# Preparation steps on ScalarE and GpSimd, turned convolution taps, and a new order of the loop's four programs

## The chip, the cores and the metric

One core of a Trainium2 chip runs the kernel. The metric is the device time of one execution in microseconds; three runs of the kernel before gave 3437.45, 3444.44 and 3446.56 us (median 3444.44).

## The reference

Two residual layers on x of 4 x 1024 tokens with 256 features, each behind a layer norm with a per-batch scale and shift and in front of a per-batch gate. The first is a state-space layer (64 heads of 64, 128 states, chunks of 128 tokens), the second a mixture of 32 experts of which 8 at most are kept. Cut to what the change touches:

```python
h = _layernorm(x) * (1 + ca) + sa
zxbcdt = h @ W_in                          # z: 4096 columns, x B C: 4096 + 256, dt: 64
xbc = silu(causal_conv(xbc, conv_w, 4 taps) + conv_b)
dt = softplus(dt + dt_bias)
dA_cs = cumsum(dt * A)                     # within a chunk of 128
Y = einsum(C, B, exp(dA_cs_i - dA_cs_j) masked, dt * x)   # within the chunk
state = exp(dA_cs_last) * state + einsum(B, exp(dA_cs_last - dA_cs), dt * x)
Y = Y + einsum(C, state_before, exp(dA_cs)) + D * x
y = Y * silu(z);  y = y * rsqrt(mean(y * y)) * norm_w
x = x + ga * (y @ W_out)
x = x + gb * experts(layernorm(x) * (1 + cb) + sb)
```

## The kernel before

The program is written by hand for the five engines, each with its own list of instructions and semaphores between them. It has a start, a first stage (the state-space layer) and a second stage (the experts), which the change does not touch.

**Blocks, iterations, chunks.** The first stage works on eight blocks (`sc`, "super") of 512 tokens, two to a batch element. A block has eight iterations (`k`, of 512 of the 4096 inner features, that is eight heads), an iteration four chunks of 128 tokens (`n` = 4k + c). The place of a chunk in its block is `u`, 0 to 31. Blocks with an odd number continue a sequence: their first three columns of the convolution need the last three of the block before.

**One iteration.** TensorE makes four x tiles (`x_tile`, six matmuls of 128x512 each, L450 to L452) in one bank, `bp`, and four gate tiles (`z_tile`, the same lines), of which two use `bp` and two the bank `bs`. ScalarE takes an x tile out with the last tap and the bias (`tap`, L895); VectorE adds the other three taps from the bank (`conv`, L1293), and only then may the next x tile overwrite it. In odd blocks VectorE also adds the three edge columns (L1288), made by POOL in `edges` during the even block. For each chunk TensorE turns x (`turn_x`, L522), VectorE multiplies by dt (`turned`, L1224), TensorE makes the differences of the cumulative sums (`differences`, L536), ScalarE takes their exponential (`grown`, L911), VectorE multiplies by the masked product of B and C (`mixed`, L1234), TensorE forms the state's part (`state_out`, L552), which VectorE scales (`scaled_out`, L1245), and adds the chunk's part (`chunk_out`, L571); VectorE adds D x (`y_of`, L1273), POOL multiplies by the gate (`gated`, L1667), TensorE projects (`project`, L608). POOL makes `dtx_dec` (`decayed`, L1654) and decays the state (`scale_state`, L1641); TensorE makes the new part (`state_in`, L591, bank `bs`) and VectorE adds it (`state_sum`, L1259, L1262). Weights for the x and gate tiles of later iterations are split into a high part by ScalarE (`wx_high` L919, `wz_high` L928) and a low part by POOL (`low_x` L1603, `low_z` L1609). In the first block POOL also folds the norm weight into `wout` (`fold`, L1619), and stores of it go out for the later blocks. ScalarE squares the gated y (`square`), POOL sums the squares (`add_square`, L1683).

**Preparation of the next block.** The steps of `pro` (norm, h, dt, B, C, cumulative sums and their three bf16 parts) are spread over the chunks of the block before: `slot(n)` runs the ones due at `u`. On VectorE each step waits for its own end. The bank `bs` serves these steps, two gate tiles, and `state_in`. The results of the block's projection are normed by VectorE (`normed`, L1324) and added to x by POOL (`residual`, L1729).

**What sets the order.** The body of `for k in range(-3, NIT + 2)` in each of the four engines' programs, written out as a list of calls. The queue SP issues nearly all DMAs, in the order of its own loop over chunks.

```python
            def conv(k, i, tap):
                ...
                if tap == 0:
                    v.wait_ge(a_tap, GT * k + i + 1)
                    if sc % 2 == 1:
                        ...
                        v.tensor_tensor(at[:, 0:HALO], at[:, 0:HALO], edge_w[:, GT * g + i, :], ALU.add).then_inc(d_edge, 1)
                        v.wait_ge(d_edge, (k - NGRP * (sc + 1) // 2) * GT + i + 1)
                else:
                    v.wait_ge(d_cv, HALO * (GT * k + i) + tap)
                shift = tap + 1
                v.scalar_tensor_tensor(out=at[:, shift:SUP], in0=bp[:, 0:SUP - shift], scalar=cw[:, GT * g + i, HALO - shift:HALO - shift + 1],
                                       in1=at[:, shift:SUP], op0=ALU.mult, op1=ALU.add).then_inc(d_cv, 1)
```

## Time and profile before

| | us | |
|---|---|---|
| median of three runs | 3444.44 | 3437.45 to 3446.56 |
| the profiled execution | 3445.87 | its span 3444.0 us, mean granted clock 0.971 |
| TensorE (PE) busy | 3176.3 | 92% of the span |
| VectorE (DVE) busy | 2456.6 | 71% |
| GpSimd (POOL) busy | 1846.5 | 54% |
| ScalarE (ACT) busy | 1787.2 | 52% |
| chain that ended last | | PE 66%, DVE 21%, "issue" 6%, ACT 3%, POOL 3% |

The first stage's loop runs from about 60 to 2430 us, the second stage from about 2450 us to the end. Busy time of an engine is the union of its instructions' spans; a wait is the idle time before an instruction, and its releaser is the instruction that ended it. The granted clock is 1.00 where TensorE runs at 2.4 GHz and 0.5 where it runs at 1.2 GHz; a stretch's figure is the mean.

### The profile page before, as it was taken

The page shows a single profiled execution, that of the slowest core. Times are in us where ns is not written, and L with a number is a line of the kernel's source. Part 1 is how long each engine was busy: PE and PEld are TensorE (multiplying, and loading weights), DVE is VectorE, ACT ScalarE, POOL GpSimd, SP SyncE. Part 2 cuts the span into 40 slices and gives each one's busy share as a digit, 9 for nine tenths or more (in the row PEclk, how much of TensorE's full clock was granted, in tenths as well). Part 3 has the DMA queues.
Part 4 walks back from the last instruction along what each step waited for, and adds up shares of the span by engine and source line. Part 5 has one row for each costly group of instructions (what it writes and reads, how often), then busy time and mean ns, then how long its engine had stood idle before and what let it go on. Part 6 is the DMA issues. An engine that isn't in the chain of part 4 may idle for free.

```text
span 3444.0 us, 61332 instructions
## 1 busy us (share of the span) xinstructions
PE 3176.3 (92%) x21120; PEld 2616.9 (76%) x21120; DVE 2456.6 (71%) x5217; ACT 1787.2 (52%) x3068; POOL 1846.5 (54%) x1788
## 2 busy tenths in 40 slices
PE   5989998999999899999989989999589999999999
PEld 3666776776777677677767767777489999999999
DVE  5767787888778878778877877787466555555554
ACT  2555665666665566665556656656333333333332
POOL 1666665566665566666556766666653333233233
PEclk7999999999999999999999999999799999999999
DMA  2222222322222222222223223222300000000000
GB/s 80 83 70 84 86 67 69 92 75 76 71 86 80 69 76 82 69 75 83 78 72 89 66 57 86 82 82 69 142 8 7 14 8 14 8 14 7 8 14 7
DMA packets 204374, 206.99 MB, mean 60 GB/s; under 512 B 21760, under 2 KB 160704, under 8 KB 203296
## 3 DMA queue, kind: packets, MB, share of 16 engines
q1 hardware_dynamic: 204064, 202.95, 20.2%
q8 instruction: 184, 3.01, 0.4%
q14 instruction: 126, 1.03, 0.1%
HBM read 187.69 MB, written 15.20 MB: 59 GB/s over the span
## 4 chain that ended last, share of the span: by engine, by line
PE 66%; DVE 21%; issue 6%; ACT 3%; POOL 3%; SPq 0%; DMA 0%; DVEq 0%; ACTq 0%; POOLq 0%
PE bank L608 7%; PE bank L450 7%; PE bank L770 6%; PE bank L771 6%; PE bank L772 6%; PE bank L452 6%; PE bank L451 6%; PE bank L571 5%; DVE x_t L1293 5%; PE bank L591 4%; PE bank L552 3%; PE bank L522 3%; PE bank L536 2%; DVE x_t L1288 1%; DVE x_t L1273 1%
## 5 line engine op out<-in xcount | busy, mean ns | idle before, releaser
L1667 POOL TENSOR_TENSOR z_t<-z_t,x_t 128x512 f32<-128x512 f32 x256 | 331.8, 1296 | 610.0 <-DVE x_t L1273 610.0
L1778 POOL TENSOR_TENSOR hid_lo<-hid,hid_hi 128x256 fp32r<-128x256 f32 x384 | 284.1, 740 | 638.9 <-ACT hid_hi L1031 638.8
L1293 DVE SCALAR_TENSOR_TENSOR x_t<-bank,cw,x_t 128x511 f32<-128x511 f32 (+2 forms) x768 | 573.2, 746 | 59.2 <-ACT x_t L895 43.8
L608 PE MATMUL bank<-wout,z_t 128*128 128x256 f32 x2048 | 492.0, 384 | 2.8 <-POOL z_t L1667 2.8
L608 PEld LDWEIGHTS bank<-wout,z_t 128*128 128x128 f32 x2048 | 389.2, 193 | 93.2 <-issue 33.8
L1041 ACT ACTIVATE hid<-bank 128x256 f32<-128x256 f32 x384 | 147.1, 383 | 596.4 <-PE bank L772 596.2
L770 PE MATMUL bank<-h_hi,wgu_hi 128*128 128x256 f32 x1536 | 442.9, 288 | 9.8 <-issue 9.8
L771 PE MATMUL bank<-h_lo,wgu_hi 128*128 128x256 f32 x1536 | 436.9, 284 | 0.0
L772 PE MATMUL bank<-h_hi,wgu_lo 128*128 128x256 f32 x1536 | 435.4, 283 | 0.0
L911 ACT ACTIVATE bank<-bank 128x512 f32<-128x512 f32 x512 | 280.1, 580 | 278.0 <-PE bank L536 276.5
L1511 DVE TENSOR_TENSOR hid<-hid,bank 128x256 f32<-128x256 f32 x384 | 161.6, 421 | 357.0 <-PE bank L772 307.1
L1224 DVE TENSOR_TENSOR dtx<-bank,dt 128x512 f32<-128x512 f32 x256 | 176.1, 688 | 299.6 <-PE bank L522 278.9
L1234 DVE TENSOR_TENSOR mix<-bank,gram 128x512 f32<-128x512 f32 x512 | 351.2, 686 | 45.0 <-ACT bank L911 43.1
L571 PEld LDWEIGHTS bank<-mix,dtx 128*64 128x64 f32 x4096 | 222.3, 137 | 176.2 <-issue 176.2
L571 PE MATMUL bank<-mix,dtx 128*64 128x128 f32 x4096 | 283.5, 281 | 58.9 <-DVE bank L1245 58.5
L1683 POOL TENSOR_TENSOR sq_acc<-sq_acc,sq_tile 128x512 f32<-128x512 f32 x248 | 317.9, 1282 | 0.7
L1273 DVE SCALAR_TENSOR_TENSOR x_t<-x_t,dcol,bank 128x128 f32<-128x128 f32 x1024 | 286.4, 343 | 32.4 <-PE bank L571 30.0
L770 PEld LDWEIGHTS bank<-h_hi,wgu_hi 128*128 128x128 f32 x1536 | 296.8, 193 | 10.7 <-issue 10.7
L1641 POOL TENSOR_TENSOR state<-state,decays 128x512 f32<-128x512 f32 x192 | 202.7, 1056 | 186.4 <-PE bank L552 186.3
L771 PEld LDWEIGHTS bank<-h_lo,wgu_hi 128*128 128x128 f32 x1536 | 297.2, 193 | 0.0
L772 PEld LDWEIGHTS bank<-h_hi,wgu_lo 128*128 128x128 f32 x1536 | 296.9, 193 | 0.1
L895 ACT ACTIVATE x_t<-bank,cb,cw 128x512 f32<-128x512 f32 x256 | 198.3, 775 | 158.8 <-PE bank L452 158.8
(212 smaller groups left out, 7749.0 us busy)
## 6 DMA issues: line engine op xcount, KB each, us to landing
grow<-exp_cs SPq DMA_DIRECT2D x448, 128.0 KB, 3.6
wx_raw<-in_w_in SPq DMA_DIRECT2D x64, 512.0 KB, 4.3
wz_raw<-in_w_in SPq DMA_DIRECT2D x64, 512.0 KB, 4.1
wout<-w_out_norm SPq DMA_DIRECT2D x56, 512.0 KB, 3.4
wgu_raw<-in_wgu SPq DMA_DIRECT2D x4, 1536.0 KB, 14.7
x_ln<-in_x SPq DMA_DIRECT2D x8, 512.0 KB, 4.7
wout<-in_w_out SPq DMA_DIRECT2D x8, 512.0 KB, 3.7
rows_m<-cs_parts SPq DMA_DIRECT2D x256, 6.0 KB
```

The lines of the kernel that those rows point to most:

```text
L571: mm = pe.matmul(bi[HD * a:HD * (a + 1), i * P:(i + 1) * P], dtx[:, n % 2, h * HD:(h + 1) * HD], mix[:, n % 2, h // 4, (h % 4) * P:(h % 4 ...
L608: mm = pe.matmul(bacc[c // 2][:, (c % 2) * DM:(c % 2 + 1) * DM], z_t[:, k % 2, i, c * P:(c + 1) * P], wout[:, k % 2, i, :], start=(g == 0 ...
L770: pe.matmul(out, w_h, x_h, start=start, stop=False, **kw)
L771: pe.matmul(out, w_h, x_l, start=False, stop=False, **kw)
L772: return pe.matmul(out, w_l, x_h, start=False, stop=stop, **kw)
L911: act.activation(bu[q][:, :], bu[q][:, :], ACT.Exp).then_inc(a_ex, 1)
L1234: v.tensor_tensor(four(mix[:, n % 2, q, :]), four(bu[q][:, :]), gram[:, sc % 2, c * P:(c + 1) * P].unsqueeze(1).to_broadcast([P, 4, P]), A ...
L1273: ins = v.scalar_tensor_tensor(out=at, in0=at, scalar=dcol[:, m:m + 1], in1=bi[:, i * P:(i + 1) * P], op0=ALU.mult, op1=ALU.add)
L1293: v.scalar_tensor_tensor(out=at[:, shift:SUP], in0=bp[:, 0:SUP - shift], scalar=cw[:, GT * g + i, HALO - shift:HALO - shift + 1], in1=at[: ...
L1667: pool.tensor_tensor(z_t[:, k % 2, :, at], z_t[:, k % 2, :, at], x_t[:, k % 2, :, at], ALU.mult).then_inc(p_gate, 1)
L1683: pool.tensor_tensor(acc, acc, sq_tile[:, j % 2, :], ALU.add).then_inc(p_sq, 1)
L1778: pool.tensor_tensor(hid_lo[:, m % HIDS, :], hid[:, m % 3, :], hid_hi[:, m % HIDS, :].bitcast(F32), ALU.subtract).then_inc(ff_lo, 1)
```

## The change

**Steps that move to another engine.** From VectorE to POOL: the normalisation of x (`xh0` to `xh3`). From VectorE to ScalarE: h (`h0`, `h1`, now a scaled and biased read of the bank, and `hh` reads the bank again in place of h), `u`, the copies `cs`, `hi`, `pa0`, `lg0`, `mid`, `pa1` and the two parts' transposes `t0`, `t1`. The waits follow (`dve_pro` becomes `act_pro` or `pool_pro`). The steps' due chunks move a little: `pt1` and `t1` from u = 22 to 24, `ct`/`ecs` to 25, `bt` to 26.

**Taps turned.** The convolution's taps from the bank come in the order of shifts 3, 2, 1 in place of 1, 2, 3. Shift 3 does not touch the first three columns, so the edge addition of odd blocks follows the first tap, and the second tap waits for it.

**Other work moved.** `normed` from u = 8, 9, 11, 14 to 6, 8, 18, 22; `residual` from 18 to 24; SP's `store_mid` from 20 to 25, `store_parts` from 24 to 25, `store_ecs` from 26 to 27.

**The loops' order.** All four bodies are written anew; TensorE's changes least. Cut to the core:

```diff
-                now = {9: ["hh0"], 10: ["hh1"], 12: ["ex", "rawb", "tb"], 13: ["rawc", "tc"], 21: ["decays"], 24: ["ecs"], 25: ["bt"]}
+                now = {8: ["h0", "hh0"], 9: ["h1", "hh1"], 12: ["ex", "u", "rawb", "tb"], 13: ["rawc", "tc"], 18: ["cs", "hi", "pa0"],
+                       20: ["lg0", "mid", "pa1"], 21: ["decays"], 22: ["t0"], 24: ["t1"], 25: ["ecs"], 26: ["bt"]}
...
+                    dst = h32[:, k, :] if len(name) == 2 else h_hi[:, sc % 2, k, :]
+                    inc(act.activation(dst, bs[:, :], ACT.Identity, bias=sa_t[:, k, b:b + 1], scale=ca_t[:, k, b:b + 1]))
...
                 if tap == 0:
                     v.wait_ge(a_tap, GT * k + i + 1)
-                    if sc % 2 == 1:
-                        if i == 0:
-                            v.wait_ge(p_edge, k - NGRP * (sc + 1) // 2 + 1)
-                        v.tensor_tensor(at[:, 0:HALO], at[:, 0:HALO], edge_w[:, GT * g + i, :], ALU.add).then_inc(d_edge, 1)
-                        v.wait_ge(d_edge, (k - NGRP * (sc + 1) // 2) * GT + i + 1)
                 else:
                     v.wait_ge(d_cv, HALO * (GT * k + i) + tap)
-                shift = tap + 1
+                    if tap == 1 and sc % 2 == 1:
+                        v.wait_ge(d_edge, (k - NGRP * (sc + 1) // 2) * GT + i + 1)
+                shift = HALO - tap
...
+                if tap == 0 and sc % 2 == 1:
+                    if i == 0:
+                        v.wait_ge(p_edge, k - NGRP * (sc + 1) // 2 + 1)
+                    v.tensor_tensor(at[:, 0:HALO], at[:, 0:HALO], edge_w[:, GT * g + i, :], ALU.add).then_inc(d_edge, 1)
...
+                    pool.tensor_scalar(x_ln[:, c, :], x_ln[:, c, :], mv[:, c, 0:1], rstd[:, c:c + 1], ALU.subtract,
+                                       ALU.mult).then_inc(p_pro, 1)
...
-                if u == 18 and sc > 0:
+                if u == 24 and sc > 0:
                     residual(sc - 1)
-                now = {9: ["hl0"], 10: ["hl1"], 16: ["l0", "l1", "l2"]}
+                now = {5: ["xh0", "xh1"], 6: ["xh2", "xh3"], 9: ["hl0"], 10: ["hl1"], 16: ["l0", "l1", "l2"]}
```

Three places show what the new order moves. First POOL in the first block, around the fold of `wout` (`wx_lo` is the low part of the x weights, `edge_w` and `edge_p` the edge products, `sq_acc` the sum of squares). Before:

```order
L1683 TENSOR_TENSOR sq_acc<-sq_acc,sq_tile 128x512
L1603 TENSOR_TENSOR wx_lo<-wx_raw,wx_hi 128x1024
L1698 TENSOR_TENSOR edge_w<-edge,cw 128x12
L1699 TENSOR_TENSOR edge_p<-edge,cw 128x4x2
L1700 TENSOR_TENSOR edge_p<-edge,cw 128x4
L1702 TENSOR_TENSOR edge_w<-edge_w,edge_p 128x4x2
L1704 TENSOR_TENSOR edge_w<-edge_w,edge_p 128x4
L1619 TENSOR_SCALAR wout<-wout,nw 128x256 x4
L1654 TENSOR_TENSOR dtx_dec<-dtx,decays 128x512 x2
```

Now:

```order
L1650 TENSOR_TENSOR state<-state,decays 128x512
L1612 TENSOR_TENSOR wx_lo<-wx_raw,wx_hi 128x1024
L1707 TENSOR_TENSOR edge_w<-edge,cw 128x12
L1708 TENSOR_TENSOR edge_p<-edge,cw 128x4x2
L1709 TENSOR_TENSOR edge_p<-edge,cw 128x4
L1711 TENSOR_TENSOR edge_w<-edge_w,edge_p 128x4x2
L1713 TENSOR_TENSOR edge_w<-edge_w,edge_p 128x4
L1628 TENSOR_SCALAR wout<-wout,nw 128x256 x4
L1586 TENSOR_SCALAR x_ln<-x_ln,mv,rstd 128x256 x2
L1676 TENSOR_TENSOR z_t<-z_t,x_t 128x4x128
L1663 TENSOR_TENSOR dtx_dec<-dtx,decays 128x512
L1692 TENSOR_TENSOR sq_acc<-sq_acc,sq_tile 128x512
```

The group from `wx_lo` to the fold keeps its inner order, but a gated product (and here two of the normalisation's instructions, which are new on POOL) comes between it and the first `dtx_dec`. What lets the group start is `wx_hi` on ScalarE, in the second place: a plain iteration from the x tiles' silu (L934, now L971) to the gate tiles' (L942, now L979). Before:

```order
L934 ACT_TABLE_LOAD
L934 ACTIVATE x_t<-x_t 128x512 x3
L905 ACTIVATE sq_tile<-z_t 128x512
L942 ACTIVATE z_t<-bank 128x512 x2
L919 ACTIVATE wx_hi<-wx_raw 128x1024
L942 ACTIVATE z_t<-bank 128x512 x2
L911 ACT_TABLE_LOAD
L911 ACTIVATE bank<-bank 128x512 x2
L905 ACTIVATE sq_tile<-z_t 128x512
L894 ACTIVATE edge<-bank 128x3
L895 ACTIVATE x_t<-bank,cb,cw 128x512
L928 ACTIVATE wz_hi<-wz_raw 128x1024
```

Now:

```order
L956 ACTIVATE wx_hi<-wx_raw 128x1024
L948 ACT_TABLE_LOAD
L948 ACTIVATE bank<-bank 128x512 x2
L971 ACT_TABLE_LOAD
L971 ACTIVATE x_t<-x_t 128x512
L979 ACTIVATE z_t<-bank 128x512 x2
L942 ACTIVATE sq_tile<-z_t 128x512
L979 ACTIVATE z_t<-bank 128x512 x2
L948 ACT_TABLE_LOAD
L948 ACTIVATE bank<-bank 128x512
L965 ACTIVATE wz_hi<-wz_raw 128x1024
L948 ACTIVATE bank<-bank 128x512
```

`wx_hi` moved from between the gate tiles to ahead of them, `wz_hi` from behind the first x tile's tap (L895) to between the two exponentials (L948) ahead of it. The third place is VectorE in the fifth iteration of an odd block (u = 18 and 19), between the D x additions (L1273, now L1276) and the scaled product (L1245, now L1248) that `chunk_out` waits for. Before:

```order
L1234 TENSOR_TENSOR mix<-bank,gram 128x512
L1147 COPY cs<-bank 128x256
L1154 CAST cs_hi<-cs 128x256
L1158 CAST parts<-cs_hi 128x32x8
L1288 TENSOR_TENSOR x_t<-x_t,edge_w 128x3
L1293 SCALAR_TENSOR_TENSOR x_t<-bank,cw,x_t 128x511
L1293 SCALAR_TENSOR_TENSOR x_t<-bank,cw,x_t 128x510
L1245 TENSOR_TENSOR bank<-grow,bank 128x512
L1160 TENSOR_TENSOR cs_r<-cs,cs_hi 128x256
L1162 CAST cs_mid<-cs_r 128x256
L1164 CAST parts<-cs_mid 128x32x8
L1166 TENSOR_TENSOR parts<-cs_r,cs_mid 128x32x8
```

Now:

```order
L1276 SCALAR_TENSOR_TENSOR x_t<-x_t,dcol,bank 128x128 x4
L1327 SCALAR_TENSOR_TENSOR x_mid_sb<-x_mid_sb,rms,ga_row 128x256
L1237 TENSOR_TENSOR mix<-bank,gram 128x512
L1293 SCALAR_TENSOR_TENSOR x_t<-bank,cw,x_t 128x509
L1298 TENSOR_TENSOR x_t<-x_t,edge_w 128x3
L1248 TENSOR_TENSOR bank<-grow,bank 128x512
L1173 TENSOR_TENSOR cs_r<-cs,cs_hi 128x256
L1237 TENSOR_TENSOR mix<-bank,gram 128x512
L1293 SCALAR_TENSOR_TENSOR x_t<-bank,cw,x_t 128x510
L1293 SCALAR_TENSOR_TENSOR x_t<-bank,cw,x_t 128x511
```

The copies to `cs`, `cs_hi` and `parts` have left VectorE, the edge addition stands behind one tap instead of ahead of it, one tap stands ahead of the scaled product instead of two, and both mixed products of the chunk (L1237) now come in this place.

## Rows read from the trace of the kernel before

**Rows 1.** Stretches: us; busy us (instructions) of PE, PEld, DVE, ACT, POOL; PEclk, DMA share, GB/s.

```profile
118.50:399.30 280.80, 254.45 (x1463) 189.62 (x1461) 199.14 (x369) 158.04 (x248) 188.05 (x186) 0.94 0.27 78
731.10:986.60 255.50, 243.18 (x1471) 185.69 (x1469) 203.36 (x374) 158.63 (x249) 169.19 (x162) 0.98 0.26 74
434.30:471.00 36.70, 33.65 (x217) 26.46 (x215) 30.40 (x57) 21.30 (x31) 22.23 (x18) 1.00 0.26 75
1095.00:1137.10 42.10, 36.60 (x214) 27.19 (x215) 34.75 (x63) 24.01 (x36) 21.83 (x16) 0.97 0.30 82
1137.10:1181.20 44.10, 37.56 (x217) 28.89 (x217) 33.36 (x63) 23.88 (x35) 25.43 (x20) 0.93 0.20 58
1428.50:1470.10 41.60, 36.15 (x211) 27.20 (x211) 32.10 (x59) 24.07 (x39) 27.52 (x26) 0.95 0.20 60
1506.30:1539.50 33.20, 33.20 (x211) 25.67 (x209) 24.57 (x48) 22.76 (x38) 22.70 (x22) 1.00 0.31 83
2370.70:2405.50 34.80, 32.96 (x209) 25.47 (x207) 26.92 (x52) 21.29 (x31) 20.87 (x16) 1.00 0.17 48
```

**Rows 2.** Groups by line, PE, 118.5 to 399.3: xcount | busy, mean | idle before, releaser.

```profile
L591 PE MATMUL bank<-dtx_dec,b_n 128*128 128x512 f32 x56 | 35.4, 718 | 19.3 <-POOL dtx_dec L1654 19.3
```

**Rows 3.** Timeline of POOL and PE, first block: start, us, what, [idle before <-releaser].

```profile
289.69 2.38 POOL L1603 TENSOR_TENSOR wx_lo<-wx_raw,wx_hi 128x1024 fp32r<-128x1024 f32 x1
...
293.10 3.62 POOL L1619 TENSOR_SCALAR wout<-wout,nw 128x256 f32<-128x256 f32 x4
296.68 2.04 POOL L1654 TENSOR_TENSOR dtx_dec<-dtx,decays 128x512 f32<-128x512 f32 x2
...
297.78 1.50 PE L591 MATMUL bank<-dtx_dec,b_n 128*128 128x512 f32 x2 [2.76 <-POOL dtx_dec L1654]
```

**Rows 4.** Timeline of PE from the last x tile's end, an even block.

```profile
1501.30 1.05 PE L552 MATMUL bank<-c_tt,state 128*128 128x128 f32 x8
...
1514.39 0.60 PE L522 MATMUL bank<-ident_sb,x_t 128*128 128x128 f32 x4
1516.21 1.02 PE L591 MATMUL bank<-dtx_dec,b_n 128*128 128x512 f32 x2
```

**Rows 5.** Timeline of DVE, POOL and PE, fifth iteration of an odd block.

```profile
1173.16 1.24 DVE L1158 CAST parts<-cs_hi 128x256 f32<-128x256 bf16 x1
1174.43 2.19 DVE L1288 TENSOR_TENSOR x_t<-x_t,edge_w 128x3 f32<-128x3 f32 x1
...
1174.20 2.39 POOL L1729 TENSOR_TENSOR x_mid_sb<-x_mid_sb,x_res 128x1024 f32<-128x1024 f32 x1
...
1178.93 1.92 PE L571 MATMUL bank<-mix,dtx 128*64 128x128 f32 x16 [3.59 <-DVE bank L1245]
```

**Rows 6.** Timeline of ACT, a plain odd iteration, after the gate tiles.

```profile
2379.82 1.07 ACT L911 ACTIVATE bank<-bank 128x512 f32<-128x512 f32 x2
...
2381.73 0.78 ACT L895 ACTIVATE x_t<-bank,cb,cw 128x512 f32<-128x512 f32 x1 [0.31 <-PE bank L452]
2382.41 1.05 ACT L928 ACTIVATE wz_hi<-wz_raw 128x1024 fp32r<-128x1024 f32 x1
```

**Rows 7.** Timeline of POOL, DVE and PE, a plain odd iteration.

```profile
2395.43 2.37 POOL L1609 TENSOR_TENSOR wz_lo<-wz_raw,wz_hi 128x1024 fp32r<-128x1024 f32 x1
2399.64 1.27 POOL L1667 TENSOR_TENSOR z_t<-z_t,x_t 128x512 f32<-128x512 f32 x1 [1.85 <-DVE x_t L1273]
2400.88 1.26 POOL L1683 TENSOR_TENSOR sq_acc<-sq_acc,sq_tile 128x512 f32<-128x512 f32 x1
...
2400.91 1.25 DVE L1288 TENSOR_TENSOR x_t<-x_t,edge_w 128x3 f32<-128x3 f32 x1 [0.75 <-ACT x_t L895]
...
2404.47 1.09 PE L571 MATMUL bank<-mix,dtx 128*64 128x128 f32 x16 [1.36 <-DVE bank L1245]
```

**Rows 8.** Groups by line, DVE, 120 to 2430.

```profile
L1098 DVE TENSOR_SCALAR x_ln<-x_ln,mv,rstd 128x256 f32<-128x256 f32 x28 | 27.7, 989 | 0.5
```

**Rows 9.** Timeline of DVE, fourth iteration of an odd block.

```profile
1133.87 2.32 DVE L1131 SCALAR_TENSOR_TENSOR c_tt<-raw_bc,cw,c_tt 128x512 f32<-128x512 f32 x3
```

More of the change, by code:

```diff
@@ L231, in pool_pro @@
             return p_pro, sc * len(POOL_STEPS) + POOL_STEPS.index(name) + 1
+        by_group = lambda ap: ap.rearrange("p (q h) -> p q h", h=GH)
+        part = lambda a: parts[:, :, :, a, :].rearrange("p c g h -> p (c g) h")
         def heads_bc(table, c, g):
@@ L704, in _ @@
                     gate_rows()
-            for k in range(-3, NIT + 2):
+            for k in range(-3, NIT + 1):
                 n = CH * k
-                state_in(n)
-                project(n - 1)
-                differences(n + 2)
-                slot_end(n)
-                state_out(n + 1)
-                x_tile(k + 1, 1)
-                project(n)
-                state_in(n + 1)
                 chunk_out(n + 1)
+                slot_end(n + 1)
                 differences(n + 3)
-                slot_end(n + 1)
+                turn_x(n + 3)
                 x_tile(k + 1, 2)
@@ L721, in _ @@
                 state_in(n + 2)
-                turn_x(n + 3)
                 project(n + 1)
@@ L740, in _ @@
                 differences(n + 5)
+                state_in(n + 4)
+                x_tile(k + 2, 0)
+                project(n + 3)
+                slot_end(n + 4)
+                differences(n + 6)
+                state_out(n + 5)
                 turn_x(n + 6)
-                x_tile(k + 2, 0)
+                x_tile(k + 2, 1)
+                state_in(n + 5)
+                project(n + 4)
             sum_squares(NSUP - 1)
@@ L978, in _ @@
                 n = CH * k
+                silu_z(k, 0)
+                silu_z(k, 1)
+                square(k - 1, 0)
+                silu_z(k, 2)
+                silu_z(k, 3)
+                silu_bc(k - 1)
+                grown(n + 1, 0)
+                wz_high(k + 1)
+                outs(k, 0)
+                grown(n + 1, 1)
+                tap(k + 1, 0)
+                square(k - 1, 1)
+                grown(n + 2, 0)
+                slot(n)
+                grown(n + 2, 1)
+                square(k - 1, 2)
                 tap(k + 1, 1)
```

232 lines of the change are left out of this document (109 added, 123 removed), and 3 rows, old and new, of the table now.

## The prediction

> **What bounds the kernel now.** Start with the shares of busy time in the table above: TensorE 92% of the span, VectorE 71%. They are averages, so the next view is the table of stretches, cut where an iteration of the first stage's loop (64 iterations, eight to a block of 512 tokens) begins its gate tiles [rows 1]. A plain iteration of a block with an even number takes 33.20 us and TensorE is busy for all of it: nothing but TensorE sets its length. A plain iteration of an odd block takes 34.80 us with 32.96 us busy. The iterations that carry much of the preparation of the next block are longer by far: 42.10 us (the fourth of a block), 44.10 and 41.60 us (the fifth, odd and even). The granted clock in the fifth is 0.93 and 0.95, so part of the extra is TensorE at 1.2 GHz after it had stood idle. And seven iterations of the first block take 280.80 us where the same seven of the third block, which computes the same, take 255.50 us. So what can be gained in this stage is the idle time in these three places; the expert stage behind it runs unchanged code and is priced at nothing.
>
> Who ends the idle time is in the groups and the timeline. In the first block it is `state_in` (L591), which waits for POOL's `dtx_dec`: 19.3 us over the seven [rows 2], 2.76 us at a time [rows 3], and the granted clock over them is 0.94 against 0.98 in the third block. `dtx_dec` stands in POOL's order behind `wx_lo` (2.38 us) and the fold of the norm weight into `wout` (3.62 us). In the fifth iteration it is `chunk_out` (L571), 3.59 us, for VectorE's scaled product (L1245) [rows 5]: ahead of it VectorE copied `parts` for 1.24 us and then needed 2.19 us for the addition of three edge columns. That addition is tiny; it ended at 1176.62, 0.03 us behind POOL's 2.39 us residual addition, which had started just before it. The plain odd iteration shows the same on a small scale: the edge addition took 1.25 us and ended with POOL's 1.26 us `sq_acc`, and `chunk_out` waited 1.36 us [rows 7].
>
> **The change part by part.** *1. First block.* `wx_high` moves ahead of the gate tiles and with it POOL's `wx_lo` and the fold. From the end of an iteration's last x tile POOL's path to `dtx_dec` is now: tap 0.78, `wx_hi` 1.05 (as the equal-sized `wz_hi`) [rows 6], `wx_lo` 2.38, the edge products 1.0 (the gap between `wx_lo` and the fold), fold 3.62 and `dtx_dec` 1.02 [rows 3], with a gated product of 1.27 [rows 7] before the last: 11.1 us. TensorE gets from that tile's end (start of `state_out`, 1501.30) to `state_in` (1516.21) in 14.9 us, less the 1.8 us from 1514.39 on, since the turn and the x tile there now come behind it: 13.1 us [rows 4]. The fold is covered with 2 us to spare; a gated product that comes 2 us late would uncover it, and the wait would be back. Bounds: nothing, and the whole 25.3 us between the two stretches in [rows 1]. I take **-20**, the visible idle time and little of the clock.
>
> *2. The fifth iteration of seven blocks.* VectorE loses the copies `cs`, `cs_hi`, `parts` (two of three) and `cs_mid`; the residual addition moves to another iteration, so the edge addition no longer waits for it. 1.24 + 2.19 us [rows 5] and one tap of some 0.75 leave the path to `chunk_out`; about 0.3 us of the addition stays, and a normed product, `cs_r` and a mixed product (some 0.5, 0.4 and 0.7) come in ahead of the same `chunk_out`: its 3.59 us shrink by 2.2 or so; I take 2.1. Clock: 0.93 of 44.10 us is 3.1 us lost; half of it comes back. Against that, `wz_high` (1.05 us) now stands between the two exponentials ahead of the tap of x tile 0, and x tile 1 waits for the convolution behind that tap: about half of it shows, +0.5. The new ScalarE copies run while TensorE works on x tile 3; they delay its tap by half a us at most, and that is inside the +0.5. The sum is -2.1 - 1.5 + 0.5 = **-3.1 each, -22** over seven. Bounds per block: +1 and -9.3 (44.10 less a plain 34.80).
>
> *3. Edge addition behind the first tap, in 25 plain iterations of odd blocks.* Taps 2, 1, 0 instead of 0, 1, 2 cover the same columns, so their time is the same; the addition and its wait leave the start of the chain. The 1.84 us of idle time (34.80 less 32.96) would go, were the addition not still dependent on POOL. For x tile 0 it now meets `wz_lo`: counted from the end of `wz_hi`, an exponential of 0.54 (half of 1.07), the tap of 0.78 [rows 6] and one convolution tap of some 0.75 let the addition ask after 2.1 us; POOL, done with a gated product and `dtx_dec`, starts the 2.37 us `wz_lo` [rows 7] after some 1.3 us and ends after 3.7. The addition waits about 1.5 us, TensorE has 0.3 us of other work left there, so x tile 1 waits 1.2 us. Gain 1.84, loss 1.2 and a little: **-0.5 each, -12.5**. Bounds: -1.6 each (the even iteration's 33.20), and +1.0 each.
>
> *4. Normalisation on POOL.* Four instructions of 0.989 us [rows 8] leave VectorE in the second iteration (36.70 us, against 34.80 plain), four on POOL come in. POOL has room: in a plain iteration it is busy for 20.87 of 34.80 us. **-4** over seven blocks; bounds 0 and -13 (7 x 1.9). The row for the price on POOL is the fold's instruction, the same operation on the same shape: four in 3.62 us [rows 3], 0.9 each. The Trainium skill (GPSIMD Engine Reference, section Performance versus the Vector engine) puts an elementwise instruction on GpSimd at about twice VectorE's time; by that the four would take an estimated 7.8 us, each pair would hold the gated product behind it by 2 us more, and the sum below would be about -40 in place of -53. The row decides here.
>
> *5. The fourth iteration* (42.10 us) keeps its VectorE work: denominators, reciprocal, filter taps for B and C. The three taps for C, 2.32 us [rows 9], now stand ahead of the mixed product that `chunk_out` waits for, where they were behind its last input; a normed product leaves, and the taps for B now run beside TensorE's projection for C. **+0.5 each, +3.5**; bounds -3 and +3 each.
>
> *6. The rest.* ScalarE takes some 6 us per block more (two extra reads of a bank for h at 0.78 as a tap, copies of 256 and 512 columns); it is busy for 21.29 of 34.80 us, so this hides, except in the start, where h, its rounded copy and the next turn are in a row: **+1.5** once. SP now waits in one step for the residual, then stores `x_mid` and the parts; the loads queued behind it (rows and growth factors of two chunks ahead) are needed more than an x tile later: 0.
>
> Sum: -20 - 22 - 12.5 - 4 + 3.5 + 1.5 = -53.5. From the profiled execution's 3445.87 us that is 3392.4; the median of the three runs is 1.4 us below the profiled one, so **3391 us**.
>
> **The rivals.**
> *A. The edge addition starves TensorE* (slower). If x tile 1 waits not 1.2 but some 2.8 us in odd plain iterations, as `state_in` did [rows 3], the clock drops each time. A drop costs 1.6 us: the first block's 0.94 against 0.98 is 11 us over seven. Then each of 25 iterations loses 1 us of wait and 1.6 us of clock instead of gaining 0.5: +77 on the sum, **3468**. For it: both edge rows end with a POOL instruction, and POOL's longest instruction is now there. Against: the 1.36 us wait of [rows 7] left the clock at 1.00, and TensorE's order gives half a us. [...] The Trainium skill (SBUF — State Buffer, section SBUF: two separate sides) has this as a rule: a VectorE instruction with two SBUF inputs and a GpSimd instruction lock a shared port pair, and the later one waits for all of the other. The two edge rows agree. Chance 0.10.
> *B. Only the fold.* Part 1 comes, and the searched order trades one wait for another elsewhere: **3424**. For it: VectorE's chain from tile to tile is unchanged in length, and `wz_high` and the C taps now stand where they can hurt. 0.15.
> *C. The fold stays in the way*, as a load or a gated product comes late: the change doesn't do there what its order says; -33: **3411**. 0.07.
> *D. Nearly all idle time goes*: plain odd iterations at 33.2 (-40), -25 in the first block, -5 for each fifth, -10 for the second: about -110, **3335**. 0.08.
>
> **How the numbers follow.** My forecast (3365 to 3410) has 0.53; the 0.07 left is for small mishaps that end at no change. What can be told from no change here is about 0.3%, 10 us. Faster by more: forecast, C, D and most of B, 0.79. Within: 0.10. Slower: rival A and a little, 0.11. The range takes in D's neighbourhood and the unfavourable ends of parts 2 and 3 and reaches from 3345 to 3450; outside lie most of A and a part of D.
>
> **What would show it.** Right: `state_in` no longer ended by `dtx_dec` and the first block's seven iterations near 260 us; the fifth iterations below 41 us; odd plain ones at 34.3 with idle time before x tile 1 and edge additions of about 1.5 us that end with `wz_lo`; fourth ones about as long as now. Wrong: a first block as long as now (part 1), odd plain iterations above 35.5 with a clock below 1 (rival A) or at 33.2 (part 3 too small).

## The result, and the profile after

The changed kernel takes 3425.37 us (median of four runs, 3420.28 to 3428.37), the kernel before, on the same chip, 3443.43 (four runs, 3437.45 to 3446.56): a ratio of 0.9944, 95% interval 0.9931 to 0.9958. That is 18 us faster where 53 were forecast, above the 3365 to 3410 of the forecast and within 2 us of rival B's 3424. The profiled execution took 3428.37 us with a span of 3426.5, so its 17.5 us less of span are what the places below have to add up to.

The table of stretches first, cut where an iteration begins its gate tiles, as in [rows 1]: the first block's iterations two to eight, then the first five iterations of an odd block, an even block's fifth and seventh, and a plain odd one of the last block (us; busy us (instructions) of PE, PEld, DVE, ACT, POOL; PEclk, DMA share, GB/s).

```profile
121.10:376.60 255.50, 240.03 (x1440) 185.20 (x1461) 193.99 (x353) 163.35 (x260) 194.79 (x187) 0.98 0.30 86
967.30:1004.90 37.60, 32.88 (x205) 25.57 (x207) 32.29 (x62) 22.73 (x33) 20.92 (x16) 1.00 0.30 86
1004.90:1041.90 37.00, 35.17 (x212) 27.63 (x215) 27.36 (x53) 21.07 (x31) 25.04 (x21) 0.95 0.26 73
1041.90:1081.30 39.40, 35.56 (x228) 28.57 (x231) 30.45 (x55) 24.71 (x35) 25.82 (x20) 0.98 0.26 74
1081.30:1125.50 44.20, 38.07 (x213) 28.57 (x214) 36.25 (x60) 24.94 (x37) 21.77 (x16) 0.92 0.24 73
1125.50:1167.00 41.50, 36.10 (x216) 28.23 (x217) 30.96 (x57) 24.97 (x38) 23.22 (x19) 0.95 0.23 65
1416.60:1455.70 39.10, 34.74 (x209) 26.71 (x211) 29.94 (x53) 24.63 (x42) 25.34 (x25) 0.98 0.21 62
1490.30:1523.90 33.60, 33.34 (x212) 26.16 (x213) 24.80 (x48) 23.04 (x38) 25.09 (x23) 1.00 0.35 98
2356.70:2391.20 34.50, 32.58 (x205) 25.53 (x207) 26.89 (x52) 20.56 (x30) 20.85 (x16) 1.00 0.22 63
```

The first block fell from 280.8 to 255.5 us, the fifth iterations from 44.1 and 41.6 to 41.5 and 39.1. But the odd third and fourth iterations grew (36.7 and 42.1 before [rows 1]), and so did the odd first one, which took 35.0 before:

```profile
986.60:1021.60 35.00, 32.95 (x208) 25.45 (x207) 29.75 (x62) 22.24 (x33) 20.88 (x16) 1.00 0.31 92
1058.30:1095.00 36.70, 35.82 (x232) 28.10 (x231) 30.59 (x60) 21.99 (x33) 23.74 (x18) 1.00 0.26 74
```

(both lines are of the kernel before.) Added up over the seven blocks behind the first, and by the place in the block, after less before:

| place | us |
|---|---|
| start and very first iteration | +2.5 |
| first block, seven iterations | -25.3 |
| first iterations | +6.5 |
| second | -1.2 |
| third | +12.8 |
| fourth | +11.7 |
| fifth | -15.5 |
| sixth | -5.9 |
| seventh, eighth | +0.1 |
| last iteration, experts, end | -3.2 |
| sum | -17.5 |

So all of the gain is the first block's. Behind it the fifth and sixth iterations gave 21.4 us, and the first, third and fourth took 30.9 back. Who holds TensorE now? Groups of PE by line, 120 to 2430 us: xcount, busy and mean, then the idle time before them with its releasers.

```profile
L595 PE MATMUL bank<-dtx_dec,b_n 128*128 128x512 f32 x440 | 224.9, 593 | 1.4 <-ACT z_t L979 1.4
L454 PE MATMUL bank<-h_hi,wx_hi 128*128 128x512 f32 x496 | 238.4, 481 | 43.1 <-DVE x_t L1293 41.4
L540 PE MATMUL bank<-rows_m,cols_m 128*128 128x512 bf16 x314 | 111.2, 383 | 100.3 <-DVE mix L1237 81.3 <-issue 14.4
```

`state_in` (L595) lost its 19.3 us [rows 2]. The new wait is `differences` (L540; a part of its records is missing here, hence the count), 81.3 us behind `mixed`; the same line of the kernel before, in the same view:

```profile
L536 PE MATMUL bank<-rows_m,cols_m 128*128 128x512 bf16 x502 | 152.5, 384 | 4.2 <-DVE mix L1234 4.2
```

What makes `mixed` late is seen in the timeline of POOL, DVE and PE in an odd third iteration (start, us, what, idle before):

```profile
1075.84 2.35 POOL L1612 TENSOR_TENSOR wx_lo<-wx_raw,wx_hi 128x1024 fp32r<-128x1024 f32 x1 [2.68 <-ACT wx_hi L956]
1076.17 2.29 DVE L1134 SCALAR_TENSOR_TENSOR dt_abs<-dt_raw 128x256 f32<-128x256 f32 x1
...
1078.63 0.69 DVE L1237 TENSOR_TENSOR mix<-bank,gram 128x512 f32<-128x512 f32 x1
...
1079.38 0.39 PE L540 MATMUL bank<-rows_m,cols_m 128*128 128x512 bf16 x1 [2.77 <-DVE mix L1237]
```

Read it upwards. TensorE (the last line) waits 2.77 us for a mixed product, which stands in VectorE's new order behind the preparation's `slot`; there `dt_abs`, started 0.33 us behind POOL's `wx_lo`, ends 0.27 us behind it. In the end of an odd first iteration the instruction that is caught is an edge addition:

```profile
999.78 2.34 POOL L1612 TENSOR_TENSOR wx_lo<-wx_raw,wx_hi 128x1024 fp32r<-128x1024 f32 x1 [1.07 <-ACT wx_hi L956]
1000.03 2.11 DVE L1298 TENSOR_TENSOR x_t<-x_t,edge_w 128x3 f32<-128x3 f32 x1
1002.06 0.68 DVE L1248 TENSOR_TENSOR bank<-grow,bank 128x512 f32<-128x512 f32 x1
1002.66 0.68 DVE L1237 TENSOR_TENSOR mix<-bank,gram 128x512 f32<-128x512 f32 x1
...
1003.40 0.39 PE L540 MATMUL bank<-rows_m,cols_m 128*128 128x512 bf16 x1 [2.64 <-DVE mix L1237]
```

Call an instruction of VectorE caught when it ends only just behind a POOL instruction that was under way as it began. By groups of VectorE's lines over 120 to 2430 us, three kinds lose most by it, each with two operands in SBUF: the edge addition, `dt_abs` and `cs_r` (in the kernel before 529, 628 and 419 ns in the mean). The normed product (477 to 1411 ns) and the taps for B and C (739 to 1676 ns) are caught at times too.

```profile
L1298 DVE TENSOR_TENSOR x_t<-x_t,edge_w 128x3 f32<-128x3 f32 x128 | 88.6, 692 | 0.0
L1134 DVE SCALAR_TENSOR_TENSOR dt_abs<-dt_raw 128x256 f32<-128x256 f32 x7 | 16.6, 2373 | 0.0
L1173 DVE TENSOR_TENSOR cs_r<-cs,cs_hi 128x256 f32<-128x256 f32 x7 | 16.3, 2324 | 0.0
```

The collision that was foretold is there too, at x tile 0's edge addition (end of `wz_lo` 981.83, of the addition 981.84, and TensorE's wait for x tile 1):

```profile
979.45 2.38 POOL L1618 TENSOR_TENSOR wz_lo<-wz_raw,wz_hi 128x1024 fp32r<-128x1024 f32 x1
...
980.38 1.46 DVE L1298 TENSOR_TENSOR x_t<-x_t,edge_w 128x3 f32<-128x3 f32 x1
...
983.53 0.50 PE L454 MATMUL bank<-h_hi,wx_hi 128*128 128x512 f32 x1 [1.32 <-DVE x_t L1293]
```

And the four normalisations on POOL, priced at 0.9 us each:

```profile
L1586 POOL TENSOR_SCALAR x_ln<-x_ln,mv,rstd 128x256 f32<-128x256 f32 x28 | 34.0, 1221 | 0.0
```

### The profile page after: what moved, and what is told of

Its sections match the earlier page's. It is cut to its first block, busy times and chain, and to the rows that moved or that the text cites. A ratio compares the mean times of both kernels' runs of the same rounds, so it can differ in the third digit from the quotient of the medians.

```text
span 3426.5 us, 61195 instructions
## 1 busy us (share of the span) xinstructions
PE 3150.4 (92%) x20928; PEld 2623.6 (77%) x21120; DVE 2411.5 (70%) x5097; ACT 1832.4 (53%) x3156; POOL 1894.3 (55%) x1820
## 4 chain that ended last, share of the span: by engine, by line
PE 69%; DVE 18%; issue 6%; ACT 5%; POOL 2%; DMA 0%; SPq 0%; DVEq 0%; ACTq 0%; POOLq 0%
PE bank L612 7%; PE bank L454 7%; PE bank L575 7%; PE bank L456 6%; PE bank L455 6%; PE bank L774 6%; PE bank L775 6%; PE bank L776 6%; DVE x_t L1293 5%; PE bank L595 4%; PE bank L556 3%; PE bank L526 2%; PE bank L540 2%; DVE x_t L1298 2%; ACT x_t L932 2%
## 5 line engine op out<-in xcount | busy, mean ns | idle before, releaser
L1293 DVE SCALAR_TENSOR_TENSOR x_t<-bank,cw,x_t 128x509 f32<-128x509 f32 (+2 forms) x768 | 572.1, 745 | 151.1 <-ACT x_t L932 138.9
L612 PE MATMUL bank<-wout,z_t 128*128 128x256 f32 x2048 | 486.9, 380 | 3.7 <-POOL z_t L1676 2.8
L612 PEld LDWEIGHTS bank<-wout,z_t 128*128 128x128 f32 x2048 | 385.9, 190 | 130.5 <-issue 74.2
L948 ACT ACTIVATE bank<-bank 128x512 f32<-128x512 f32 x512 | 288.7, 583 | 359.3 <-remote 245.5
L1237 DVE TENSOR_TENSOR mix<-bank,gram 128x512 f32<-128x512 f32 x512 | 340.9, 684 | 24.6 <-ACT bank L948 22.4
L1663 POOL TENSOR_TENSOR dtx_dec<-dtx,decays 128x512 f32<-128x512 f32 x224 | 233.6, 1043 | 196.8 <-DVE dtx L1227 196.6
L1276 DVE SCALAR_TENSOR_TENSOR x_t<-x_t,dcol,bank 128x128 f32<-128x128 f32 x1024 | 286.9, 343 | 48.0 <-PE bank L575 45.6
L454 PE MATMUL bank<-h_hi,wx_hi 128*128 128x512 f32 x512 | 247.9, 484 | 55.3 <-DVE x_t L1293 53.7
```

Of the source, the lines that this page charges most:

```text
L454: pe.matmul(out, w_h[:, k, at], x_h[:, k, :], start=(k == 0), stop=False)
L612: mm = pe.matmul(bacc[c // 2][:, (c % 2) * DM:(c % 2 + 1) * DM], z_t[:, k % 2, i, c * P:(c + 1) * P], wout[:, k % 2, i, :], start=(g == 0 ...
L948: act.activation(bu[q][:, :], bu[q][:, :], ACT.Exp).then_inc(a_ex, 1)
L1237: v.tensor_tensor(four(mix[:, n % 2, q, :]), four(bu[q][:, :]), gram[:, sc % 2, c * P:(c + 1) * P].unsqueeze(1).to_broadcast([P, 4, P]), A ...
L1276: ins = v.scalar_tensor_tensor(out=at, in0=at, scalar=dcol[:, m:m + 1], in1=bi[:, i * P:(i + 1) * P], op0=ALU.mult, op1=ALU.add)
```

## The experiments

The theory behind the result: the fold gains what the first block shows, steps and taps little besides, and the rest of the new order takes time back in two ways, by a place of the mixed products behind other work, and by VectorE instructions that meet POOL's two long subtractions. The first rival: the moved steps themselves cost time. The second: they carry all of the gain outside the fold. Each time below is a median of four runs or more; ratios are to the kernel before in the same session.

**1. The fold alone**, in the kernel before:

```diff
                 edges(k + 1)
-                if k > -1:
-                    fold(k + 1)
                 decayed(n + 4)
                 decayed(n + 5)
+                if k > -1:
+                    fold(k + 1)
```

> The kernel before with one move on POOL: the fold of wout goes behind the two dtx_dec that state_in waits for. Theory (the change's gain is the fold's cover in the first block and nothing else): state_in's 19.3 us of idle time go, the first block's seven iterations fall from 280.8 to 255-260 us, the whole to 3420-3425 us, as much as the changed kernel. Rival (the fold's wait is only replaced by the next one in the block): 3437 or more.

3418.48 us, 0.9921 (0.9905 to 0.9938): two moved lines give as much as the whole change or a little more (the two intervals overlap). The seven iterations:

```profile
121.30:374.10 252.80, 241.91 (x1462) 183.51 (x1460) 199.55 (x368) 157.94 (x248) 188.07 (x186) 0.99 0.31 87
```

**2. `wz_lo` later** in the changed kernel, away from x tile 0's edge addition:

```diff
                 decayed(n + 3)
+                low_z(k + 1)
                 slot(n + 1)
...
                 decayed(n + 5)
-                low_z(k + 2)
                 add_square(k, 0)
```

> The changed kernel with low_z (2.37 us on POOL) moved from where x tile 0's edge addition meets it to behind decayed(n+3) of the next iteration. Theory (the lock on POOL's instruction holds the edge addition): edge additions of about 1.5 us fall to 0.2-0.6, x tile 1's wait of 1.3 us goes, plain odd iterations 34.5 to 33.3, the whole 25 to 35 us below the changed kernel, 3390-3400. Rival (the convolution's chain is late for another reason, or gated products are delayed by low_z's new place): plain odd iterations stay within 0.3 of 34.5, 3415-3430.

3422.82 us, 0.9932 (0.9915 to 0.9949): not to be told from the changed kernel. The theory's half about x tile 1 held: its wait went (L454 from 43.1 to 14.4 us of idle time in the view by groups, and the last block's seven iterations from 242.9 to 234.9 us). But the gated product now stands behind `wz_lo`, as the rival had it, and the projection (L612) waits for it, 1.9 to 2.2 us in each second iteration of the six blocks between the first and the last:

```profile
L612 PE MATMUL bank<-wout,z_t 128*128 128x256 f32 x2024 | 485.7, 383 | 16.9 <-POOL z_t L1676 16.2
L454 PE MATMUL bank<-h_hi,wx_hi 128*128 128x512 f32 x496 | 238.9, 482 | 14.4 <-DVE x_t L1293 12.7
```

In the mean the even second iterations grew from 33.4 to 36.9 us and the odd fourth ones from 44.3 to 46.0. One wait had taken the place of another.

**3. The mixed products first**, in VectorE's loop of the changed kernel:

```diff
                 y_of(n + 2)
-                slot(n + 2)
                 mixed(n + 3, 0)
+                mixed(n + 3, 1)
+                slot(n + 2)
                 conv(k + 1, 3, 0)
                 scaled_out(n + 3)
                 slot(n + 3)
-                mixed(n + 3, 1)
```

> The changed kernel with VectorE's two mixed products of chunk n+3 ahead of slot(n+2), the first tap of x tile 3 and slot(n+3). Theory (differences(n+4) waits for these products because the new order put them behind the preparation steps): the idle time before differences of 2.2 to 5.0 us in the first, third, fourth and fifth iterations goes; chunk_out then waits for the scaled product by about half as long; 2 us less in each such iteration, 40 to 50 us in all, 3375-3390. Rival (the same wait comes back in full at chunk_out or the next x tile): 3415-3425.

3392.83 us, 0.9848 (0.9831 to 0.9864), 32 us below the changed kernel and 3 us above the theory's band. The wait of `differences` is all but gone:

```profile
L540 PE MATMUL bank<-rows_m,cols_m 128*128 128x512 bf16 x502 | 151.6, 381 | 8.7 <-DVE mix L1237 8.6
```

**4. The edge addition from the bank.** It stays in its place with its three columns, but its second operand is the bank `bp` (so it adds another product than the reference's):

```diff
-                    v.tensor_tensor(at[:, 0:HALO], at[:, 0:HALO], edge_w[:, GT * g + i, :], ALU.add).then_inc(d_edge, 1)
+                    v.scalar_tensor_tensor(out=at[:, 0:HALO], in0=bp[:, 0:HALO], scalar=cw[:, GT * g + i, 0:1],
+                                           in1=at[:, 0:HALO], op0=ALU.mult, op1=ALU.add).then_inc(d_edge, 1)
```

> The changed kernel with the edge addition of odd blocks replaced by an instruction of the same three columns that takes the bank in place of edge_w (the three columns then hold another sum: that part of the result is left out). Theory (the addition's time is the wait for POOL, not work): all 128 take about 0.15 us; plain odd iterations 34.5 to about 33, the odd blocks' first, third and fourth iterations 1 to 2 us shorter, the whole 45 to 70 us less than the changed kernel, 3355-3380. Rival (it is work or the semaphore that costs): the instruction stays above 0.4 us and the whole above 3410.

3373.92 us, 0.9798 (0.9781 to 0.9814): 51 us below the changed kernel. The view of one line gives count and least, median and greatest duration in ns; the first row is the changed kernel's, the second this run's:

```profile
L1298 DVE TENSOR_TENSOR x_t<-x_t,edge_w x128: 151/519/2111, 354.6 to 2388.3; 128x3 f32<-128x3 f32 x128
```

```profile
L1298 DVE SCALAR_TENSOR_TENSOR x_t<-bank,cw,x_t x128: 206/211/218, 353.8 to 2335.2; 128x3 f32<-128x3 f32 x128
```

**5. The steps in the old order.** The changed kernel with the bodies of the four loops (fold included) as they were before; the diff is the loops, undone. Everything else of the change stays: the steps, the taps, and the later `normed`, `residual` and stores.

> The moved preparation steps and the turned taps of the changed kernel, but the four loops in the order of the kernel before (fold too where it was). Theory (the new order costs what steps and fold give): differences have no idle time behind mixed in the odd blocks' first and third iterations, the first block stays at 280 us, and the time is 3425 to 3440 us, as the taps and steps are worth 5 to 20 us by themselves. Rival 1 (the moved steps themselves cost: normalisation on POOL and copies on ScalarE delay gated products and tiles): 3448 to 3465 us, with odd blocks longer than 299 us. Rival 2 (the steps carry the whole of the gain outside the fold): under 3420 us.

3393.28 us, 0.9853 (0.9837 to 0.987). The second rival held, which thought more of the steps than the theory did: steps and taps (with the other moved work) are worth 51 us, without the fold. The stretches: first block (not helped, 277.3), an odd block's third and fifth iterations, an even fifth.

```profile
120.50:397.80 277.30, 249.40 (x1441) 187.97 (x1460) 188.92 (x354) 163.91 (x260) 192.78 (x190) 0.95 0.27 79
1038.20:1074.00 35.80, 34.99 (x230) 28.15 (x231) 26.09 (x55) 23.35 (x34) 24.06 (x19) 1.00 0.26 76
1116.90:1158.00 41.10, 35.99 (x214) 27.84 (x217) 30.99 (x58) 25.06 (x38) 23.32 (x19) 0.96 0.21 60
831.80:868.30 36.50, 34.12 (x207) 26.04 (x210) 28.45 (x54) 25.63 (x43) 25.28 (x25) 1.00 0.21 63
```

This even fifth iteration has 5.1 us less than in [rows 1] (the other two 3.5 and 4.9), and its granted clock is 1.00 in place of 0.95.

**6. Only the taps turned**, in the kernel before (the hunk of `conv` in the diff above, nothing else).

> The kernel before with nothing but the taps turned and the edge addition behind the first tap. Theory as in the prediction's part 3: some 0.4 us less in each of 25 plain odd iterations and the like in the seven others, 3428 to 3438 us, edge additions at 0.35 to 0.5 us in the mean. Rival 1 (the edge additions meet a POOL instruction at the new place as well): 3441 to 3450 us, mean still 0.5 to 0.7 us. Rival 2 (the columns of the taps count, since the first tap behind the edge is now a shorter one): under 3425 us.

3438.2 us, 0.9979 (0.997 to 0.9989): 6 us, with edge additions of 467 ns in the mean (529 before). The theory's sign, and 0.2 us above its band: the plain iterations of the last block fell from 34.8 to 33.7, but the odd third and fourth ones grew, to 38.4 and 43.4.

**7. The edge addition in columns**, in the changed kernel; the sum is the reference's:

```diff
-                    v.tensor_tensor(at[:, 0:HALO], at[:, 0:HALO], edge_w[:, GT * g + i, :], ALU.add).then_inc(d_edge, 1)
+                    for h in range(HALO):
+                        ins = v.tensor_scalar(at[:, h:h + 1], at[:, h:h + 1], edge_w[:, GT * g + i, h:h + 1], None, ALU.add)
+                    ins.then_inc(d_edge, 1)
```

> The changed kernel with the same result, its edge addition written as three additions of one column each, with the edge's column as a scalar operand, so that each has one tensor of SBUF as operand and not two. Theory (the edge addition is long because VectorE waits for POOL while both want the same port for a second SBUF operand): each column takes 60 to 200 ns, never over 0.5 us, and the time falls as it did with the bank as operand, to 3373 to 3388 us. Rival 1 (any small SBUF operation of VectorE waits for POOL in this place): columns of up to 2.4 us, 3415 to 3435 us. Rival 2 (three instructions cost more than the waits): 3390 to 3412 us with columns near 0.2 us.

3386.88 us, 0.983 (0.9814 to 0.9847). The three take 0.61 us together, hardly less than the one in the mean, and still 38 us went, as none is ever long:

```profile
L1299 DVE TENSOR_SCALAR x_t<-x_t,edge_w x384: 194/203/208, 352.7 to 2347.5; 128x1 f32<-128x1 f32 x192
```

**8. Both repairs**, 3 and 7 together.

> The changed kernel with the mixed products ahead of slot (as in the run before) and the edge additions as three columns. Theory (two separate costs, -32 and up to -51 us): if they add in full 3342 us, with the share that comes back at the x tiles 3350 to 3366 us, faster than every version so far. Rival 1 (both take away the same idle time, since a long edge addition is what delayed the mixed products): 3368 to 3380 us. Rival 2 (the columns wait for POOL as the one addition did): 3388 to 3400 us.

3359.56 us, 0.9755 (0.9739 to 0.9772): 66 us below the changed kernel, of 32 + 38 by themselves. They are two costs that nearly add, as the theory had it.

**9 and 10. Steps and fold in the old order**, without and with the columns: run 5 with run 1's edit, then with run 7's.

> Moved steps and turned taps with the loops in the order of the kernel before, and only the fold moved behind the two decayed products, as in the first run. Theory (steps and taps -51, fold -26, two separate places): first block's seven iterations near 255 us and 3365 to 3372 us, 55 us below the changed kernel, which has both and a new order besides: so that much is what the rest of the new order costs. Rival (fold and steps share their gain in the first block, or the fold in its new place delays a gated product): 3380 to 3393 us.

> The kernel of the run before with the edge additions as three columns. Theory (what the edge addition costs is the meeting with POOL, and in the old order of VectorE it is met as well, mean 396 ns with the longest over 1 us): 10 to 20 us below the run before, 3348 to 3360 us. Rival (three instructions of 0.2 us each cost more than the one of 0.4 us in the mean, since the old order meets POOL seldom): equal or up to 10 us above the run before. If it is below 3356 us it beats the repaired new order (3359.6).

3366.89 us, 0.9785 (0.9769 to 0.9802), and 3373.37, 0.9795 (0.9777 to 0.9813). Steps and fold add to the us (51 + 26 = 77): the rest of the new order costs the changed kernel 58 us. The columns bring nothing in the old order (here the theory missed and its rival held), where the median edge addition takes 185 ns (run 5): the repair is worth something only where the meeting happens at a bad place.

**11. Normalisation back on VectorE**, in run 5 (the four `xh` steps in VectorE's list and slots as before).

> Moved steps and turned taps in the loops of the kernel before (the run at 3393 us), but the four normalisation instructions of a block back on VectorE. It measures part 4 of the prediction (-4 us) by itself. If part 4 is right the time is 3394 to 3400 us. Rival 1 (POOL is the better place by far, since VectorE's chain sets the second and third iterations): 3405 to 3420 us, with the second and third odd iterations back at 36 to 37 us. Rival 2 (POOL is slower at it and holds gated products): under 3390 us, with the wait of the projection for the gated product in the second iteration (0.8 to 1.2 us) gone.

3396.49 us, 0.9867 (0.9851 to 0.9884), against run 5's 0.9853 (0.9837 to 0.987): 3 us, which the intervals don't tell from nothing. By place, the second iterations of the six blocks between the first and the last are 3.9 us longer together (0.8 each odd one, 0.5 each even one), which is part 4's size; the whole time neither bears it out nor refutes it.

**12. POOL's loop in its old order**, fold behind the decayed products, the other three loops new.

> The changed kernel with POOL's loop alone in its order of before (fold behind the two decayed products), the other three loops new. Theory (the long edge additions of the changed kernel come from VectorE's new order meeting wx_lo and wz_lo in POOL's new order, the waits for the mixed products from VectorE's order alone): the edge additions fall from 692 ns to 400 to 550 ns in the mean, the differences still wait 2 to 4 us for the mixed products in the first, third, fourth and fifth iterations, and the time is 3400 to 3420 us. Rival 1 (POOL's order does not matter): 3422 to 3430 us. Rival 2 (the old order of POOL does not fit the new one of TensorE: gated and decayed products come late): 3435 us and more.

4067.81 us, 1.1813 (1.1793 to 1.1833): rival 2's time, by far. The edge additions fell to 227 ns, below the theory's band, but the iterations take 44 to 53 us. Three of its longest waits (waiting line, what it waited for; us in total, times, longest):

```profile
ACT sq_tile L942 <- POOL sq_acc L1692: 822.8, 137, 10.6
DVE x_t L1293 <- ACT x_t L932: 736.9, 210, 8.9
PE bank L540 <- DVE mix L1237: 277.8, 65, 7.8
```

In the changed kernel the first two are 38.2 and 125.8 us. ScalarE's `square` has two buffers, and before it fills one POOL must have added what it held. In POOL's old order that addition (`add_square`) comes late for ScalarE's new one, and the taps behind `square` in ScalarE's list, for which VectorE waits, come late with it. So what this trace shows is a late `add_square` more than the gated and decayed products that rival 2 named; no run moved `add_square` alone. One old loop does not fit three new ones.

**13 and 14. `dt_abs` one step earlier**, in the changed kernel and in run 8:

```diff
-                10: ("raw", "raw"), 11: ("abs", "edge"), 12: ("zz", "zz"),
+                10: ("raw", "abs"), 11: ("edge", "edge"), 12: ("zz", "zz"),
```

> The changed kernel with dt_abs (128x256, two operands in SBUF) one step earlier, in the place where it stood in the kernel before. Theory (dt_abs meets wx_lo, 2.37 us against 0.63 us, and the mixed product behind it comes late by that): dt_abs back at 0.6 to 0.8 us, third iterations 37.0 to 38.0 us odd and 35.5 to 36.3 us even where they are 39.3 and 37.4, and seven times 1.4 to 2 us in all: 3411 to 3417 us. Rival 1 (dt_abs now delays the other mixed product or the tap, or the next instruction with two operands in SBUF meets wx_lo in its place): third iterations and the time as they are, 3420 to 3428 us. Rival 2 (the clock stays up as well once the wait is under 1 us): under 3408 us.

> The changed kernel with the mixed products ahead of slot, the edge addition in three columns and dt_abs one step earlier. Theory (dt_abs holds the other instructions of VectorE by 1.6 us in each block, though no mixed product stands behind it now): third iterations at 36.0 us odd and 35.5 us even where they are 37.4 and 36.7, 3349 to 3355 us against 3359.6 without it. Rival (with the mixed products ahead the late dt_abs holds nothing that TensorE needs): 3357 to 3362 us.

Run 13 takes 3404.77 us, 0.9878 (0.9862 to 0.9895), below the theory's band and in its second rival's: one instruction per block moved by a chunk is worth 20 us, more than the 13.6 us (7 x 1.95) that it is shorter. The odd third iterations fell from 39.3 to 36.8 us, the fourth from 44.3 to 43.2 and from 42.3 (even) to 40.9. `dt_abs` in run 13:

```profile
L1134 DVE SCALAR_TENSOR_TENSOR dt_abs<-dt_raw 128x256 f32<-128x256 f32 x7 | 3.0, 425 | 0.2
```

On top of run 8 it gives 3349.39 us, 0.9714 (0.9696 to 0.9732), the fastest version: 96 us below the kernel before, 76 below the changed one. It is also 17 us below run 9 (0.9785, 0.9769 to 0.9802), so with its meetings repaired the new order is better than the old one. An odd third iteration of run 14:

```profile
1007.80:1043.30 35.50, 35.16 (x233) 28.21 (x231) 27.95 (x64) 24.03 (x35) 24.80 (x20) 1.00 0.26 77
```

## Why the prediction failed, point by point

*Part 1, first block* (-20): right in mechanism and place; `state_in` no longer waits for `dtx_dec`, and the granted clock came back as well (0.98 where it was 0.94), so that it measured -25.3, the end of its bounds. The stretch also holds the first of part 2's seven fifth iterations.

*Part 2, fifth iterations* (-3.1 each): -2.5 each over the six blocks that can be compared (the first block's is in part 1). The edge addition left the residual's shadow, as said. But `cs_r`, taken as "0.4", measures 2.32 us, because it now meets `wx_lo`; the mixed product behind it is late, and TensorE waits 2.80 us for it, at `differences` and not at `chunk_out`:

```profile
1161.48 2.34 POOL L1612 TENSOR_TENSOR wx_lo<-wx_raw,wx_hi 128x1024 fp32r<-128x1024 f32 x1 [1.44 <-ACT wx_hi L956]
1161.82 2.28 DVE L1173 TENSOR_TENSOR cs_r<-cs,cs_hi 128x256 f32<-128x256 f32 x1
1164.14 0.69 DVE L1237 TENSOR_TENSOR mix<-bank,gram 128x512 f32<-128x512 f32 x1
...
1164.89 0.39 PE L540 MATMUL bank<-rows_m,cols_m 128*128 128x512 bf16 x1 [2.80 <-DVE mix L1237]
```

*Part 3, plain odd iterations* (-12.5): the wait before x tile 1 was forecast as 1.2 us and is 1.32; the plain iterations of the last block take 34.5 against 34.3 forecast. Yet the 25 iterations of the forecast took in the odd blocks' first and third ones, which carry steps of the preparation, and these grew by 2.6 us each. All 25 together measured +13.5: -1.9 for the seven of the last block, +15.4 for the other 18. That is 26 of the 36 us by which the change fell short.

*Part 4, normalisation on POOL* (-4): of the right size in run 11's second iterations (-3.9), though not clear of noise in its time. The row chosen for its price, the fold's 0.92 us, is not the same operation (it only multiplies, the normalisation subtracts and multiplies) and was too short: 1.22 measured. VectorE's 0.989 [rows 8] is a mean of caught and free instructions, as the kernel before shows (least, median and greatest in ns; the second line is a cast that left VectorE as well):

```profile
L1098 DVE TENSOR_SCALAR x_ln<-x_ln,mv,rstd x32: 406/998/1474, 8.7 to 1935.1; 128x256 f32<-128x256 f32 x32
L1162 DVE CAST cs_mid<-cs_r x8: 294/294/2320, 50.3 to 2053.1; 128x256 bf16<-128x256 f32 x8
```

The Trainium skill (GPSIMD Engine Reference, section Performance versus the Vector engine) would have POOL at about twice VectorE's time. Here 1.22 us is 1.23 times the mean and 3.0 times the least, so the measurement decides. The -40 that the prediction worked out by the page adds the 2 us once to each block; for both pairs in seven blocks it would be about -25.

*Part 5, fourth iterations* (+0.5 each): +2.0 each. The taps for C ahead of a mixed product were seen, and priced against the `chunk_out` of that product; what waits first is `differences`, whose two banks are free only when both mixed products of the chunk before are done. In an odd block it waits 4.98 us:

```profile
1120.00 2.31 DVE L1154 SCALAR_TENSOR_TENSOR c_tt<-raw_bc,cw,c_tt 128x512 f32<-128x512 f32 x3
1122.35 0.69 DVE L1237 TENSOR_TENSOR mix<-bank,gram 128x512 f32<-128x512 f32 x1
...
1123.09 0.61 PE L540 MATMUL bank<-rows_m,cols_m 128*128 128x512 bf16 x1 [4.98 <-DVE mix L1237]
```

**The step that failed** is the one under "the change part by part" that took each iteration's new order as neutral unless a step was named: parts 2, 3 and 5 look at `chunk_out` and the x tiles alone. `differences` had 4.2 us of idle time in the whole loop before and was not followed; behind the change it has 81.3. It shows most in part 3's term, -12.5 forecast and +13.5 measured; the even third iterations, which no part named, grew by 5.0 us in all for the same wait (2.17 us each). Runs 3, 7 and 13 show three causes, each by an edit aimed at one: the mixed products' place (32 us), edge additions that meet `wx_lo` or `wz_lo` (38 us with columns, 51 with the bank), and `dt_abs` meeting `wx_lo` (20 us). They share idle time: together, in run 14, they give 76 and not 90.

The second miss has the opposite sign: parts 2, 4, 5 and 6, which price the moved steps, sum to -21 us. Run 5 less run 6 shows -45 for them in the old order: 4.7 us in each of the six fifth iterations (3.1 forecast), 10.4 in the sixth ones behind them and 7.7 in the odd third ones. Rival B's number came out, and its trade of one wait for another as well, but not that the fold was the only gain: it was 26 of 77 us of gains, with 58 taken back, so that the two agree is partly luck. Rival A's mechanism, a VectorE instruction caught behind POOL's longest, is a large part of what was taken back; its place was wrong (x tile 1, where the clock stayed at 1.00 in the plain stretch of the table above) and so was its size.

On that mechanism the Trainium skill (SBUF — State Buffer, section Who interferes with whom) says that a VectorE instruction with two SBUF inputs contends with a GpSimd instruction that reads SBUF, and that one with a single SBUF input outside the two-port modes doesn't. The runs agree: the same three columns take 151 to 2111 ns with two SBUF tensors, 206 to 218 with the bank as one of them, and 194 to 208 as single columns. But one tensor in SBUF is no safeguard by itself: `x_ln` and `cs_mid`, shown under part 4, read one each and are caught in the kernel before. No row shows in which mode they ran.

What stays open: whether `add_square` alone explains the 640 us of POOL's old order under the other three new loops, and whether `cs_r`, which still takes 2.2 us in run 14, would give more if it were moved too; neither was tried.

## What to carry to other kernels

An order of in-order engines is priced by following, for each instruction that moves, the consumer that waits first, and a consumer without idle time today is the one to check first. List VectorE's instructions with operands in SBUF, those with two first, beside POOL's long ones in every new order: in these traces a collision cost the rest of POOL's instruction, up to about 2 us, and a tiny addition or a 0.4 us step held TensorE. Test a bundle's parts alone before looking for one cause: here two moved lines gave as much as the whole bundle.
